# Two gates of a recurrent round from one product per feature half, with four half-height sigmoids

**Trace summary.** One profiled execution on the slowest core, in us unless ns is written; L12 is line 12 of the kernel. 1 busy time (PEld: TensorE's weight loads), 2 busy tenths in 40 slices (PEclk: granted clock), 3 DMA queues, 4 the chain that ended last, 5 costly groups with the idle time before them and its releaser, 6 DMA issues.

```text
span 5121.9 us, 54524 instructions
## 1 busy us (share of the span) xinstructions
PE 4031.7 (79%) x11433; PEld 1917.7 (37%) x11433; DVE 3142.5 (61%) x4618; ACT 2653.9 (52%) x3950; POOL 2482.7 (48%) x2768
## 2 busy tenths in 40 slices
PE   4888898897787787767878889878888888876531
PEld 2434444443333333323434334334443333433431
DVE  3766676666777777766757767656555666641231
ACT  2666666665566566554445556544444555532200
POOL 5243342425777666107747566354413333067576
PEclk9999999999898998988989999989999999987765
DMA  4211111112232332228936535433322332234431
GB/s 56 49 61 46 56 52 46 56 41 60 61 79 54 80 77 51 65 59 129 154 85 177 141 112 166 119 80 106 85 78 69 98 91 70 64 91 110 143 101 44
DMA packets 615016, 430.37 MB, mean 84 GB/s; under 512 B 429039, under 2 KB 431769, under 8 KB 614839
## 3 DMA queue, kind: packets, MB, share of 16 engines
q1 hardware_dynamic: 462409, 360.73, 23.5%
q0 software_dynamic: 76800, 64.99, 7.6%
q10 hardware_dynamic: 75650, 3.08, 1.5%
HBM read 252.17 MB, written 180.01 MB: 84 GB/s over the span
## 4 chain that ended last, share of the span: by engine, by line
PE 52%; issue 14%; POOL 12%; DVE 12%; ACT 7%; DMA 1%; SPq 1%; POOLq 0%; DVEq 0%; ACTq 0%
PE PA L491 21%; PE PB L482 13%; PE PB L491 7%; POOL rows L1630 6%; PE PA L515 4%; POOL rows L1689 3%; POOL out L1702 3%; PE PA L461 2%; DVE R L1037 2%; PE PB L476 1%; ACT L709 1%; DVE Z L986 1%; ACT R L718 1%; ACT R L720 1%; PE PA L468 1%
## 5 line engine op out<-in xcount | busy, mean ns | idle before, releaser
L1630 POOL DMA_INDIRECT rows<-table,gi x1000 | 980.6, 981 | 382.8 <-issue 280.5
L482 PE MATMUL PB<-R,mean_block 128*128 128x512 f32 x1726 | 900.5, 637 | 123.7 <-ACT R L718 108.3
L718 ACT ACTIVATE R<-PA,bcent 128x512 f32<-128x512 f32 x863 | 582.8, 687 | 668.4 <-PE PA L491 649.1
L720 ACT ACTIVATE R<-PB,eps 128x512 f32<-128x512 f32 x863 | 593.2, 687 | 332.9 <-PE PB L482 332.9
L1630 POOL DMA_INDIRECT rows<-in_x,gi x600 | 599.6, 999 | 212.6 <-issue 170.7
L986 DVE SCALAR_TENSOR_TENSOR X<-PA,bcent,R 128x512 f32<-128x512 f32 x419 | 310.8, 749 | 480.3 <-ACT R L720 469.9
L491 PE MATMUL PA<-Y,wcentred 128*128 128x512 f32 x888 | 479.7, 641 | 116.7 <-DVE Y L1029 103.9
L482 PEld LDWEIGHTS PB<-R,mean_block 128*128 128x128 f32 x1726 | 290.7, 196 | 715.2 <-issue 531.8
L986 DVE SCALAR_TENSOR_TENSOR Z<-PA,bcent,R 128x512 f32<-128x512 f32 x444 | 331.2, 746 | 299.8 <-ACT R L720 298.9
L1037 DVE SCALAR_TENSOR_TENSOR R<-PA,bias,R 128x512 f32<-128x512 f32 x296 | 220.6, 750 | 439.3 <-PE PA L515 305.9
L1582 POOL COPY gi<-src_slot 128x8 int32 (+1 forms) x125 | 30.2, 242 | 883.6 <-PE PA L468 407.5
(11 more groups left out here) (248 smaller groups left out, 7149.7 us busy)
## 6 DMA issues: line engine op xcount, KB each, us to landing
SAME<-same_d SPq DMA_DIRECT2D x175, 256.5 KB
table<-rows_o SPq DMA_DIRECT2D x150, 256.0 KB
table<-rows_o SPq DMA_DIRECT2D x300, 128.0 KB
X<-state SPq DMA_DIRECT2D x150, 256.0 KB
DEG<-inv_degree_d SPq DMA_DIRECT2D x100, 256.0 KB
rows<-in_x SPq DMA_DIRECT2D x98, 256.0 KB
out<-rows_o SPq DMA_DIRECT2D x98, 256.0 KB, 2.6
state<-X SPq DMA_DIRECT2D x75, 256.0 KB
```

Source lines behind the costliest of these rows:

```text
L482: mm(PB[b][:, :], mean_block[:, :], R[b][:, :], start=True, stop=True)\
L718: lambda b: fn(R[b][:, :], PA[b][:, :], ACT.Square, bias=bcent[:, c:c + 1]))
L720: lambda b: fn(R[b][:, :], PB[b][:, :], ACT.Abs_reciprocal_sqrt, bias=eps[:, :]))
L1630: g.indirect_dma_start(to[b][:, c * D:c * D + D], None, from_, column_of(gi[b], 8 * k + j))\
```

**Timings so far.**

| what | value |
|---|---|
| median of three runs | 5134.31 us (5127.63 to 5134.77) |
| the profiled execution, its time and its span | 5124.1 us, 5121.9 us |
| busy: PE, DVE, ACT, POOL | 79%, 61%, 52%, 48% of the span |
| chain that ended last, by engine | PE 52%, issue 14%, POOL 12%, DVE 12%, ACT 7% |
| mean granted TensorE clock | 0.909 |
| sigmoid r (L725), sigmoid z (L727) | 296 each, mean 685 and 688 ns |
| load of an activation table (L709) | 234, mean 1283 ns |

**Task.**

```python
def gru_cell(a, h, W_ih, W_hh, b_ih, b_hh):      # W_ih, W_hh: 64 x 192
    gi = a @ W_ih + b_ih                          # a: summed messages, zero for most nodes
    gh = h @ W_hh + b_hh
    i_r, i_z, i_n = jnp.split(gi, 3, axis=1)
    h_r, h_z, h_n = jnp.split(gh, 3, axis=1)
    r = jax.nn.sigmoid(i_r + h_r)
    z = jax.nn.sigmoid(i_z + h_z)
    n = jnp.tanh(i_n + r * h_n)
    return (1.0 - z) * n + z * h
...
x = _layernorm(x + _L0_gnn_ref(...)); x = _layernorm(x + _L1_gnn_ref(...))
x = _layernorm(x + _L2_gnn_ref(...)); x = _layernorm(x + _L3_gnn_ref(...))
```

**Modification.** The weight block of a round now holds `W[:, 0:128]` (r beside z) on both halves of its rows. One product of 64 rows takes the features of half h to 128 output partitions, r on 0 to 63 and z on 64 to 127. The product of h = 0 goes to PA and that of h = 1 to PB, on separate rows of PE. Four sigmoids of 64 partitions then bring r and z of each half to the partitions of that half in R and Z. The product for n, which overwrites PA, waits for the second sigmoid (`sig_low`), and the reset also waits for the third (`sig_r`).

```diff
-                product(ph, t, bs, PA, [(wat[f"hh_r{r}"], st)] + m("r"), f"gate_r{r}", waits + more)
-                product(ph, t, bs, PB, [(wat[f"hh_z{r}"], st)] + m("z"), f"gate_z{r}", [])
-                for b in bs:
-                    wait(pe, ph, f"sig_r{r}", t, b)
+                pairs = [(wat[f"hh_rz{r}"], st)] + ([(wat[f"ih_rz{r}"], MSG)] if msg else [])
+                for b in bs:
+                    for w in waits + ["message_in"] * msg:
+                        wait(pe, ph, w, t, b)
+                    for k, (w, x) in enumerate(pairs):
+                        for h, bank in enumerate((PA, PB)):
+                            half = slice(h * D, h * D + D)
+                            last = mm(bank[b][:, :], w[half, :], x[b][half, :], start=(k == 0), stop=(k == len(pairs) - 1))
+                    last.then_inc(sem_of(ph, "gates_rz"), per(ph))
+                for b in bs:
+                    wait(pe, ph, f"sig_low{r}", t, b)
                     last = mm(PA[b][:, :], wat[f"hh_n{r}"], st[b][:, :], start=True, stop=True)
                     if msg:
                         wait(pe, ph, f"sig_z{r}", t, b)
...
-                per_tile(ph, t, bs, f"sig_r{r}", [f"gate_r{r}"],
-                         lambda b: fn(R[b][:, :], PA[b][:, :], ACT.Sigmoid, bias=gate_b[:, 2 * r:2 * r + 1]))
-                per_tile(ph, t, bs, f"sig_z{r}", [f"gate_z{r}"],
-                         lambda b: fn(Z[b][:, :], PB[b][:, :], ACT.Sigmoid, bias=gate_b[:, 2 * r + 1:2 * r + 2]))
+                def sigmoid(b, gate, h, bank):
+                    from_ = slice(gate * D, gate * D + D)
+                    return fn((R, Z)[gate][b][h * D:h * D + D, :], bank[b][from_, :], ACT.Sigmoid,
+                              bias=gate_b[from_, 2 * r + gate:2 * r + gate + 1])
+                for b in bs:
+                    wait(act, ph, f"gates_rz{r}", t, b)
+                    sigmoid(b, 0, 0, PA)
+                    sigmoid(b, 1, 0, PA).then_inc(sem_of(ph, "sig_low"), per(ph))
+                    sigmoid(b, 0, 1, PB).then_inc(sem_of(ph, "sig_r"), per(ph))
+                    sigmoid(b, 1, 1, PB).then_inc(sem_of(ph, "sig_z"), per(ph))
...
                     wait(dve, ph, f"gate_n{r}", t, b)
+                    wait(dve, ph, f"sig_r{r}", t, b)
```

More of the change, by code:

```diff
@@ L56, in build @@
     sage = lambda i: norm(1 + i) + [f"scaled_norm{i}", f"added{i}"] + (["residual_mm", "relu"] if i == 0 else [])
-    gru = lambda r: [f"{s}{r}" for s in ("gate_r", "gate_z", "gate_n", "sig_r", "sig_z", "reset", "tanh",
+    gru = lambda r: [f"{s}{r}" for s in ("gates_rz", "gate_n", "sig_low", "sig_r", "sig_z", "reset", "tanh",
                                          "diff", "scaled", "hidden")]
@@ L208, in build @@
         names = (["wr0", "wr1", "wr2", "wfc", "wl0", "wl1", "wl2", "wn", "w1x", "w1e", "w2", "wres"]
-                 + [f"{n}{t}" for t in range(2) for n in ("msg_s", "msg_d", "msg_e", "ih_r", "ih_z", "ih_n",
-                                                          "hh_r", "hh_z", "hh_n")])
+                 + [f"{n}{t}" for t in range(2) for n in ("msg_s", "msg_d", "msg_e", "ih_rz", "ih_n",
+                                                          "hh_rz", "hh_n")])
         wraw = sb("wraw", [P, len(names), P])
@@ L272, in build @@
             load_block(f"msg_e{t}", one(a["L2_gnn_b_msg"][t:t + 1, :]), 4)
-            load_block(f"ih_r{t}", a["L2_gnn_W_ih"][t].rearrange("k (n f) -> k n f", n=3))
-            load_block(f"hh_r{t}", a["L2_gnn_W_hh"][t].rearrange("k (n f) -> k n f", n=3))
+            for name, w in (("ih", a["L2_gnn_W_ih"][t]), ("hh", a["L2_gnn_W_hh"][t])):
+                load_block(f"{name}_n{t}", one(w[:, 2 * D:]))
+                for h in range(H):
+                    weight_loads.append((wraw[h * D:h * D + D, names.index(f"{name}_rz{t}"), :], w[:, 0:2 * D]))
         w3 = a["L3_gnn_W1"]
@@ L507, in gates @@
             def gates(ph, t, bs, r, st, waits, msg):
-                m = lambda g: [(wat[f"ih_{g}{r}"], MSG)] if msg else []
-                more = ["message_in"] if msg else []
-                product(ph, t, bs, PA, [(wat[f"hh_r{r}"], st)] + m("r"), f"gate_r{r}", waits + more)
-                product(ph, t, bs, PB, [(wat[f"hh_z{r}"], st)] + m("z"), f"gate_z{r}", [])
+                pairs = [(wat[f"hh_rz{r}"], st)] + ([(wat[f"ih_rz{r}"], MSG)] if msg else [])
                 for b in bs:
-                    wait(pe, ph, f"sig_r{r}", t, b)
+                    for w in waits + ["message_in"] * msg:
[7 more added lines that the diff above has]
+                    wait(pe, ph, f"sig_low{r}", t, b)
                     last = mm(PA[b][:, :], wat[f"hh_n{r}"], st[b][:, :], start=True, stop=True)
```

**After the run.** Change in run time: +3.7%.

The changed kernel took 5320.24 us (median of 4 runs, 5316.41 to 5324.99) against 5132.1 us before (median of 4 runs): a ratio of 1.0368, with a 95% interval of 1.035 to 1.0386. It is slower by 188 us; 91 us had been forecast, and 5320 lies above the range.

A forecast was written before the change was run, and what follows sets the result against it. PE was taken to bound most of the kernel; +148 us without messages, -50 us with messages and some hidden in waits left about +90 us, hence 5225 us, range 5150 to 5305.

The forecast's parts named there:

- Products of 64 rows into two banks run side by side: Gate rounds on PE: packed products start 0.11 us apart, r and z cost 0.86 instead of 1.72 us a tile, saving 298 us.
- A half-height sigmoid costs a full one: ACT in gate rounds: two sigmoids added to each of 296 tiles, each as long as a full one, 343 us of ACT.
- They follow one another every 0.58 us: Sigmoids on ACT in a gate round: they start 0.58 us apart once the activation table is loaded.
- The product for n of the second tile waits for six sigmoids, 1.2 us a round on average: Gate rounds: six sigmoids instead of two before this product; 1.2 us for 123 pairs without messages, +148 us.
- Rounds with messages lose PE work and gain 50 us: 25 pairs with messages drop from 10.3 to about 8.3 us of PE, -50 us.
- Some of the rest hides in waits that exist anyway: Outside the gate rounds: part of the remaining loss hides in waits for scans and gathers, 8 us expected saved.
- The clock: PE: the new gaps in gate rounds may lower the granted clock; no price of its own.
- The picture behind the sum: PE runs its rounds in order, so whatever it waits for inside a gate round is lost to both streams.

**Why the forecast had the direction right and the size too small.**

The main cause of the slowdown is the two sigmoids that the change adds to each of 296 tiles. A sigmoid of 64 partitions takes as long as one of 128 (0.68 us), so the gate round of a pair of tiles has eight of them in series where it had four. PE runs in order and waits either inside the round or right behind it. With the packed products kept and two full-height sigmoids per tile (the gates of the two halves are then mixed up, and the other work is the same) the kernel took 4999 us, 321 less than the changed kernel; with the four sigmoids kept at half their columns it took 5100, 220 less. Four runs stand in a square:

| | two full-height sigmoids | four half-height sigmoids |
|---|---|---|
| as much gate work of PE as before | 5132 (kernel before) | 5399 (packed products done twice) |
| packed products | 4999 | 5320 (the change) |

The packing does pay: 133 us with two sigmoids, 79 with four. The sigmoids cost 321 and 267.

Point by point:

- **Products of 64 rows into two banks run side by side.** Right. Their starts lie 0.01 us apart in the trace, and r and z of a tile cost 0.86 us at full clock instead of 1.72. PE's busy time fell by only 105 of the 298 us that had been forecast, because other products took longer. The largest part is the product for n, behind the new gaps: its records took 734 to 742 ns on average instead of 592, 386 us in all instead of 283.
- **A half-height sigmoid costs a full one.** Right: 681 to 684 ns against 685 to 688.
- **They follow one another every 0.58 us.** This step failed, and it is the largest mis-sized term that a run puts a number on. They start 0.705 us apart on average. That pace was taken from sigmoids of 128 partitions, which overlap by 0.11 us. The new ones alternate between start partitions 0 and 64, and then the overlap is lost. With all of them reading from partition 0, half of the steps overlapped again (0.59 us), and the kernel took 5230 us instead of 5320: 90 us, where the forecast had fallen 97 us short (188 against 91). With each one writing where it read, both start partitions still alternated, the pace stayed at 0.705 and the time at 5321. The Trainium skill, page "ScalarE: Activation LUTs", section "What ACT_TABLE_LOAD costs", says that back-to-back activations overlap by about 93 ns. The trace agrees for the full-height ones (0.11 us) and not for the alternating ones (none).
- **The product for n of the second tile waits for six sigmoids, 1.2 us a round on average.** The mechanism was right, the size too small. The 124 rounds without messages hold PE for 7.48 us instead of 5.75, 1.73 more, and 215 us in all where 148 had been forecast. For rounds in which ACT has loaded its activation table beforehand, a loss of 0.7 us had been forecast; one such round shows 2.1 (7.3 against 5.15). About 0.5 of the difference is that the second product for n started 5.4 us into the round and not 4.9, mostly by the slower pace (5 x 0.125), and 1.0 is that this product ran at a granted clock of 0.51 after a gap of 1.69 us (1.87 us from its start to that of the next, where 0.86 is the price at full clock).
- **Rounds with messages lose PE work and gain 50 us.** The direction was right, the size was not: from 262.1 to 234.3 us, a gain of 28. A pair was to go from 10.3 to 8.3 us and went from 10.46 to 9.26 on average.
- **Some of the rest hides in waits that exist anyway.** This failed as well: the gate rounds hold PE for 187 us more and the profiled execution is 193 us longer, so about 6 us were lost outside them, where 8 had been expected to be saved.
- **The clock.** The prediction said that the new gaps may lower it and gave that no price of its own. It fell from 0.909 to 0.888. By the clock records of the traces, PE was busy at the lower level inside the gate rounds for 106 us before and for 233 us after. As a product there takes about twice as long (1.87 us against 0.86), an estimate from the 127 us is some 64 us of PE time, which is part of the rounds above. It is not the main cause: with the packed products done twice it rose to 0.912, and the kernel took 5399 us.

The picture behind the sum, that PE's wait inside the round is the loss, was too narrow. With the sigmoids that release the products for n moved ahead of the others, the rounds without messages held PE for 162 us less, and the kernel gained only 43: three waits behind the round grew by 121. What PE waits for, inside the round or behind it, comes down to ACT's serial work: with half the columns in each sigmoid ACT was busy for 256 us less, and 220 of them came off the kernel. The Trainium skill, page "TensorEngine Tiling (Array Packing)", section "Performance Considerations" (PSUM Bottleneck), warns of this: packing makes TensorE faster and not the emptying of PSUM (the memory of the banks), which may become the limit; its case is a fourfold speedup, and here r and z took half of PE's time. The trace agrees: ACT's share of the chain that ended last rose from 7% to 20%, PE's fell from 52% to 44%.

What stays open: how much of the 188 us is the clock alone (no run changed it by itself; the 64 us are an estimate), and what would come of full overlap between half-height sigmoids; only half of it was brought back, and the time fell then by 90 us where ACT's busy time fell by 73.

**What to carry to other kernels.**

Before packing products to save PE time, count the instructions that must empty the banks afterwards: here a sigmoid was paid by its columns, not by its partitions, so results that land split by halves double its price. Take the pace of a series from instructions of the same form, start partitions included, and not from a neighbour that looks alike. When a wait is moved out of an engine's way and the time hardly follows, look for the next wait on the same producer.

**What the runs showed of the hardware.**

Sigmoids in a row overlap by about 0.1 us (0.685 long and 0.58 apart at 128 partitions, 0.68 and 0.59 at 64) as long as their start partitions stay the same. Where the start partition that is written changes between 0 and 64, or the one that is read, or both, they do not overlap (0.69 to 0.71 apart). A sigmoid of 64 partitions takes 0.68 us for 512 columns and 0.47 us for 256, so half the columns save 0.21 us and half the partitions nothing. In one round in which PE did 2.0 us of products, waited 0.61 us, did one product and waited 1.69 us, its next product ran at a granted clock of 0.51 and took 1.87 us instead of 0.86.
